# Cross-attention and feed-forward kernel: score banks that start from the negated row maxima, and sums in four column tiles

**Profile.** One profiled execution on the slowest core, in us unless ns is written; L12 is line 12 of the kernel. 1 busy time (PEld: TensorE's weight loads), 2 busy tenths in 40 slices (PEclk: granted clock), 3 DMA queues, 4 the chain that ended last, 5 costly groups with the idle time before them and its releaser, 6 DMA issues.

```text
span 1383.9 us, 20473 instructions
## 1 busy us (share of the span) xinstructions
PE 1361.6 (98%) x7984; PEld 768.8 (56%) x7984; DVE 689.4 (50%) x870; ACT 641.3 (46%) x776; POOL 958.1 (69%) x485
## 2 busy tenths in 40 slices
PE   7999999999999999999999999999999999999998
PEld 3345555555554555555555555555555657887876
DVE  5445555455554545554555455545555554454532
ACT  3334545455454445444455454545547453324242
POOL 1018889988998998899889988998899671110100
PEclk9999999999999999999999999999999999999999
DMA  5240001000100010001000100100230120201000
GB/s 156 77 147 1 17 17 48 16 17 17 48 16 17 17 55 16 17 23 44 22 17 26 39 17 16 49 16 17 61 120 24 69 85 9 76 26 67 0 16 16
DMA packets 54996, 53.81 MB, mean 39 GB/s; under 512 B 13745, under 2 KB 41332, under 8 KB 54900
## 3 DMA queue, kind: packets, MB, share of 16 engines
q1 hardware_dynamic: 49044, 47.39, 11.1%
q10 hardware_dynamic: 5856, 5.11, 1.2%
HBM read 34.79 MB, written 17.56 MB: 38 GB/s over the span
## 4 chain that ended last, share of the span: by engine, by line
PE 96%; ACT 1%; DMA 1%; DVE 1%; issue 1%; SPq 0%; DVEq 0%; ACTq 0%
PE ps_o L1424 28%; PE ps_s L1411 28%; PE ps_x L1285 9%; PE ps_x L1520 7%; PE ps_s L1520 4%; PE ps_o L1343 4%; PE ps_s L1492 3%; PE ps_o L1360 2%; PE ps_s L1270 2%; PE ps_o L1332 2%; PE ps_o L1334 2%; PE ps_s L1272 2%; PE ps_x L1290 1%; PE ps_x L1302 1%; ACT hf L919 1%
## 5 line engine op out<-in xcount | busy, mean ns | idle before, releaser
L666 POOL TENSOR_TENSOR acc<-acc,prob 128x1024 f32<-128x1024 f32 x342 | 814.7, 2382 | 81.3 <-ACT prob L865 39.4
L1030 DVE TENSOR_REDUCE mxh<-ps_x 128x2 f32<-128x1024 f32 x375 | 459.7, 1226 | 455.8 <-PE ps_x L1285 455.8
L865 ACT ACTIVATE prob<-ps_s,keybias 128x1024 f32<-128x1024 f32 x416 | 440.8, 1111 | 264.3 <-PE ps_s L1411 251.3
L1424 PE MATMUL ps_o<-prob,vp 128*64 128x512 f32 x1664 | 402.9, 605 | 1.0 <-DMA vp<-v_scratch 1.0
L1424 PEld LDWEIGHTS ps_o<-prob,vp 128*64 128x64 f32 x1664 | 100.9, 136 | 190.5 <-issue 186.4
L1285 PE MATMUL ps_x<-kh,qh 64*128 64x512 f32 x750 | 169.3, 445 | 2.1 <-DVE mxh L1030 1.4
L1411 PE MATMUL ps_s<-qh,kh 64*128 64x512 f32 x832 | 167.4, 397 | 0.0
L1411 PE MATMUL ps_s<-ql,kh 64*128 64x512 f32 x832 | 165.7, 391 | 0.0
L1411 PE MATMUL ps_s<-shift,one_sel 64*128 64x512 f32 x832 | 165.3, 389 | 0.0
L1411 PE MATMUL ps_s<-qh,kl 64*128 64x512 f32 x832 | 164.9, 390 | 0.0
L666 POOL TENSOR_TENSOR acc<-prob 128x1024 f32<-128x1024 f32 x32 | 76.2, 2380 | 118.0 <-issue 91.2
(11 more groups left out here) (163 smaller groups left out, 1222.6 us busy)
## 6 DMA issues: line engine op xcount, KB each, us to landing
rb<-r_scratch SPq DMA_DIRECT2D x64, 128.0 KB, 3.0
o_scratch<-o_sb SPq DMA_DIRECT2D x32, 256.0 KB, 2.0
otb<-o_scratch SPq DMA_DIRECT2D x4, 2048.0 KB, 7.9
v_scratch<-vsb SPq DMA_DIRECT2D x13, 512.0 KB, 3.2
vp<-v_scratch SPq DMA_DIRECT2D x8, 832.0 KB, 5.0
xs<-in_x SPq DMA_DIRECT2D x4, 512.0 KB, 6.9
xres<-in_x ACTq DMA_DIRECT2D x1, 2048.0 KB, 9.4
out<-obuf SPq DMA_DIRECT2D x8, 256.0 KB, 2.1
```

The lines of the kernel that those rows point to most:

```text
L666: gp.tensor_tensor(a, so_far, term, ALU.add).then_inc(sums_p, 1)
L865: act.activation(prob[:, slot(u, s), :, :], ps_s[s % S_BUFS][:, :, :], ACT.Exp, bias=keybias[:, kt:kt + 1], scale=SCALE).then_inc(p_made, 1)
L1030: dve.reduce_max(mxh[:, :, i // MXF, i % MXF], ps[:, :, 0:MXW], AX.X).then_inc(x_free, 1)
L1424: last = pe.matmul(ps_o[qb % 2][rows(g), :], vp[u][:, kt, rows(g)], prob[:, slot(u, s), g, :], start=(kt == 0), stop=(kt == KT - 1))
```

**Starting point.**

| what | value |
|---|---|
| median of 3 runs | 1384.93 us (1384.82 to 1385.68) |
| the profiled execution, its own time | 1385.69 us |
| span of its trace | 1383.9 us |
| TensorE matmul busy | 1361.6 us, 98% |
| VectorE busy | 689.4 us, 50% |
| ScalarE busy | 641.3 us, 46% |
| GpSimd busy | 958.1 us, 69% |
| chain that ended last, TensorE's share | 96% |

**Reference program.**

```python
def xattn(x, context, ...):                      # x: 2048 x 256, context: 1601 x 192
    x = layer_norm(x, g_norm)
    q, (k, v) = x @ Wq, split(context @ Wkv)     # 16 heads x 64
    k, v = concat(null_k, k), concat(null_v, v)
    sim = einsum('hid,hjd->hij', q, k) * 64 ** -0.5
    attn = softmax(where(mask, sim, -max))
    return layer_norm(einsum('hij,hjd->hid', attn, v) @ Wout, g_out)

x = x + xattn(layernorm(x), ctx, ...)
x = x + ffn(layernorm(x), k0, k1, k2, s0, s1, s2)  # three layers of weights +1 and -1
```

**Modification.** Each score bank is first filled with the negated row maxima, and the three score passes accumulate onto them. ScalarE fills bank 0, VectorE bank 1, each by a copy of 128x1024 elements. For that the negated maxima are stored to DRAM and read back into all 128 partitions. The fourth pass of TensorE and its selecting matrix go. The sums over keys use four column tiles of 32 columns with 256 queries each in place of two of 64 columns with 512 queries, and the last key tile of each block is summed by TensorE instead of GpSimd. The cycles of the side work are set anew.

```diff
+SW = QW // 2
-BY_TENSOR = {QB * PAIRS - 1: (11, 12)}
+BY_TENSOR = {b: (12,) for b in range(QB * PAIRS - 1)} | {QB * PAIRS - 1: (11, 12)}
-K_AT, Q_AT, MX_AT, L_AT, C_AT = (3, 5, 6, 8), (11, 12, 16, 19), (23, 4, 10, 17), (9, 15, 22, 2), (17, 18)
+K_AT, Q_AT, MX_AT, L_AT, C_AT = (4, 5, 6, 10), (11, 14, 18, 19), (22, 3, 9, 16), (9, 15, 22, 2), (17, 18)
-HEAD_SA = 6
+HEAD_SA = 8
...
-        one_sel = sb("one_sel", [P, P], F32R)
-        shift = [sb(f"shift{r}", [P, QW], F32R) for r in range(2)]
+        shift = [sb(f"shift{r}", [P, 2, QW]) for r in range(2)]
...
# SyncE
+            def store_shift(n, qb):
                 b = blocks(n, qb)
                 sp.wait_ge(row_made, b + 1)
+                sp.dma_start(m_dram[n, qb].rearrange("g (t w) -> (g t) w", w=P), rowbuf[qb % 2][:, :]).then_inc(shift_stored, 16)
+
+            def spread_shift(n, qb):
+                b = blocks(n, qb)
+                sp.wait_ge(shift_stored, 16 * (b + 1))
                 if b >= 2:
-                    sp.wait_ge(s_made, KT * (b - 1))
-                for g in range(2):
-                    sp.dma_start(shift[qb % 2][g * HD:g * HD + 1, :].bitcast(F32),
-                                 rowbuf[qb % 2][4 * g:4 * g + 4, :].bitcast(F32)).then_inc(shift_set[qb], 16)
+                    for r in range(S_BUFS):
+                        sp.wait_ge(seeded[r], steps_of_bank(r, b - 1))
+                sp.dma_start(shift[qb % 2][:, :, :], m_dram[n, qb].unsqueeze(0).broadcast_to([P, 2, QW])).then_inc(shift_set[qb], 16)
...
# ScalarE
+            def seed(n, s):
+
+                qb, kt = s // KT, s % KT
+                if kt < S_BUFS:
+                    act.wait_ge(shift_set[qb], 16 * (n + 1))
+                if n or s:
+                    act.wait_ge(p_made, STEPS * n + s + 1)
+                else:
+                    act.wait_ge(x_free, HEAD_X)
+                act.activation(ps_s[0][:, :, :], shift[qb % 2][:, :, :], ACT.Copy).then_inc(seeded[0], 1)
...
                         act.activation(prob[:, slot(u, s), :, :], ps_s[s % S_BUFS][:, :, :], ACT.Exp,
                                        bias=keybias[:, kt:kt + 1], scale=SCALE).then_inc(p_made, 1)
+                    if c < CYCLES - 1:
+                        seed(n, 2 * c + 2)
+                    elif not last:
+                        seed(n + 1, 0)
...
# VectorE
+            def seed(n, s):
...
+                if n or s > 1:
+                    dve.wait_ge(p_made, STEPS * n + s + 1)
...
+                dve.tensor_copy(ps_s[1][:, :, :], shift[qb % 2][:, :, :]).then_inc(seeded[1], 1)
...
                     for j, job in plan[c]["post"]:
                         maxima(j, job, pair, ps_x)
+                    if c < CYCLES - 1:
+                        seed(n, 2 * c + 3)
+                    elif not last:
+                        seed(n + 1, 1)
                     if last and c == C_AT[0]:
                         add_four(n, u, 2)
...
# TensorE
             def sums(ps, n, qb):
 
-                pe.wait_ge(sums_p, sums_until(blocks(n, qb) + 1))
-                for g in range(2):
-                    last = pe.matmul(ps[rows(g), :], ones[:, :], acc[qb % 2][:, g, :], start=True, stop=True)
+                b = blocks(n, qb)
+                terms = [prob[:, slot(n % 2, KT * qb + kt), :, :] for kt in BY_TENSOR.get(b, ())] + [acc[qb % 2]]
+                for i, term in enumerate(terms):
+                    if i == len(terms) - 1:
+                        pe.wait_ge(sums_p, sums_until(b + 1))
+                    for q in range(4):
+                        cols = slice(q % 2 * SW, (q % 2 + 1) * SW)
+                        last = pe.matmul(ps[quarter(q), 0:SW], ones[:, 0:32], term[:, q // 2, cols], start=(i == 0), stop=(i == len(terms) - 1))
                 last.then_inc(y_job_made, 1)
...
-                pe.wait_ge(p_made, STEPS * n + s + 1)
-                if kt == 0:
-                    pe.wait_ge(shift_set[qb], 32 * (n + 1))
-                for left, cols, right, moved in ((kh[u], ks, qh[u], qs), (kl[u], ks, qh[u], qs), (kh[u], ks, ql[u], qs),
-                                                 (one_sel, slice(0, P), shift[qb % 2], slice(0, QW))):
+                pe.wait_ge(seeded[s % S_BUFS], CYCLES * n + s // 2 + 1)
+                for left, right in ((kh[u], qh[u]), (kl[u], qh[u]), (kh[u], ql[u])):
                     for g in range(2):
-                        last = pe.matmul(ps_s[s % S_BUFS][:, g, :], left[rows(g), cols], right[rows(g), moved],
-                                         start=(left is kh[u] and right is qh[u]), stop=(left is one_sel))
+                        last = pe.matmul(ps_s[s % S_BUFS][:, g, :], left[rows(g), ks], right[rows(g), qs],
+                                         start=False, stop=(right is ql[u]), skip_group_check=True)
                 last.then_inc(s_made, 1)
```

More of the change, by code:

```diff
@@ L155, in sums_of @@
     order = [kt for kt in range(KT) if kt not in BY_VECTOR.get(b, ()) + BY_TENSOR.get(b, ())]
-    return order + ["D"] if b in BY_VECTOR and b not in BY_TENSOR else order
+    return order + ["D"] if b in BY_VECTOR and b < QB * PAIRS - 1 else order
 def sums_until(b):
@@ L166, in freed_by, with sums_job, steps_of_bank @@
     return sums_until(b) + max(sums_of(b).index(kt), 1)
+def sums_job(plan, dn, qb):
+    return next(y for at in plan for y, job in at["spare"] if job == ("L", dn, qb))
+def steps_of_bank(r, b):
+    return (KT * b + 1 - r) // 2
 def plan_chain():
@@ L188, in rows, with quarter @@
     return slice(HD * g, HD * g + HD)
+def quarter(q):
+    return slice(32 * q, 32 * q + 32)
 def xattn_ffn_kernel(nc, x, ctx_in, mask, g_norm, null_kv, wq, wkv, wout, g_out, k0, k1, k2, s0, s1, s2, out):
@@ L194, in xattn_ffn_kernel @@
     s_dram = nc.dram_tensor("s_scratch", [PAIRS, QB, 2, QW], F32, kind="Internal").ap()
+    m_dram = nc.dram_tensor("m_scratch", [PAIRS, QB, 2, QW], F32, kind="Internal").ap()
     r_dram = nc.dram_tensor("r_scratch", [PAIRS, QB, 2, QW], F32, kind="Internal").ap()
@@ L230, in xattn_ffn_kernel @@
         mx = sb("mx", [P, 2, HD])
-        rowbuf = [sb(f"rowbuf{r}", [8, P], F32R) for r in range(2)]
-        one_sel = sb("one_sel", [P, P], F32R)
-        shift = [sb(f"shift{r}", [P, QW], F32R) for r in range(2)]
+        rowbuf = [sb(f"rowbuf{r}", [8, P]) for r in range(2)]
+        at["shift"] = at[""]
+        shift = [sb(f"shift{r}", [P, 2, QW]) for r in range(2)]
         s8, r8 = sb("s8", [P, 8]), sb("r8", [P, 8])
-        s_sb, rb = sb("s_sb", [P, QW]), sb("rb", [P, QW])
+        s_sb, rb = sb("s_sb", [P, SW]), sb("rb", [P, QW])
         o_sb = [sb(f"o_sb{r}", [P, QW]) for r in range(2)]
@@ L290, in xattn_ffn_kernel @@
         wo_sb = sb("wo_sb", [P, PAIRS, DIM], region="spent")
+        at["sum"] = at["spent"]
         hf = [sb(f"hf{r}", [P, QW], region="spent") for r in range(2)]
@@ L305, in xattn_ffn_kernel @@
         otb = sb("otb", [P, PAIRS, QW], region="late")
-        at["sum"] = at["late"]
         acc_d = sb("acc_d", [P, 2, QW], region="sum")
-        fT = [sb(f"fT{m}", [P, QW], region="late") for m in range(DC)]
+        fT = [sb(f"fT{m}", [P, QW], region="shift") for m in range(DC)]
         assert at["late"] <= nc.sbuf_usable_end, (at["late"], nc.sbuf_usable_end)
@@ L361, in xattn_ffn_kernel @@
         k_hi, k_lo, q_hi, q_lo = sem("k_hi"), sem("k_lo"), sem("q_hi"), sem("q_lo")
-        shift_set = [sem(f"shift_set{qb}") for qb in range(QB)]
+        shift_stored, shift_set = sem("shift_stored"), [sem(f"shift_set{qb}") for qb in range(QB)]
+        seeded = [sem(f"seeded{r}") for r in range(S_BUFS)]
         mx_made, row_made = sem("mx_made"), sem("row_made")
@@ L493, in store_v, with set_shift @@
                              vsb[kt % 2][:, :].rearrange("p (r d) -> p r d", d=P)).then_inc(v_stored[kt % 2], 16)
-            def set_shift(n, qb):
+            def store_shift(n, qb):
                 b = blocks(n, qb)
                 sp.wait_ge(row_made, b + 1)
+                sp.dma_start(m_dram[n, qb].rearrange("g (t w) -> (g t) w", w=P), rowbuf[qb % 2][:, :]).then_inc(shift_stored, 16)
+            def spread_shift(n, qb):
+                b = blocks(n, qb)
+                sp.wait_ge(shift_stored, 16 * (b + 1))
                 if b >= 2:
-                    sp.wait_ge(s_made, KT * (b - 1))
-                for g in range(2):
-                    sp.dma_start(shift[qb % 2][g * HD:g * HD + 1, :].bitcast(F32),
-                                 rowbuf[qb % 2][4 * g:4 * g + 4, :].bitcast(F32)).then_inc(shift_set[qb], 16)
+                    for r in range(S_BUFS):
+                        sp.wait_ge(seeded[r], steps_of_bank(r, b - 1))
+                sp.dma_start(shift[qb % 2][:, :, :], m_dram[n, qb].unsqueeze(0).broadcast_to([P, 2, QW])).then_inc(shift_set[qb], 16)
+            def set_shift(n, qb):
+                store_shift(n, qb)
+                spread_shift(n, qb)
             def store_sums(n, qb):
@@ L507, in store_sums @@
                 for g in range(2):
```

(56 more changed lines are left out.)

**Effect.** The kernel now needs 1.3% less time.

| | before | after |
|---|---|---|
| median | 1385.31 us (1384.82 to 1385.82) | 1367.61 us (1365.37 to 1370.36) |
| span of the profiled execution | 1383.9 us | 1365.4 us |
| TensorE matmul busy | 1361.6 us | 1321.9 us |
| VectorE, ScalarE, GpSimd busy | 689, 641, 958 us | 919, 824, 883 us |

The change is faster: ratio 0.9873, 95% interval 0.9854 to 0.9892. That is 17.7 us, where 36 us had been forecast, and 1367.61 us lies inside the range.

What follows compares the result with a forecast made beforehand. TensorE was taken to bound the attention loop; 40 to 45 us gained over eight pairs, less some 5 to 8 us in the last pair, gave 1349 us, range 1325 to 1380 us.

Steps and rivals of the forecast that it cites:

- Its price of the plain cycle: Attention loop: each of a pair's twelve cycles without side work gains about 0.1 us, from 4.39 to 4.2 to 4.3 us.
- TensorE binds: Attention loop: TensorE's instructions fill nearly the whole chain of waits, over 208 cycles of two key tiles.
- a cycle loses 0.46 us of work: TensorE in each loop cycle: dropping the shift pair from both key tiles saves 0.23 us apiece, 96 us in all.
- a ring around the seeds: Score banks in the loop: refilling must wait until the exponential has read the bank, so a cycle takes 4.2 to 4.3 us.
- ScalarE's ring: ScalarE in each cycle: scores to exponential 1.13 less 0.23, exponentials 2.12, seed 1.06, handing over 0.1 to 0.2 us.
- a ring through VectorE: VectorE in each cycle: two maxima of 1226 ns, a seed of about 1.1 us and the shared maxima bank's turn.
- a pair gains 5 to 6 us: Each of eight pairs: twelve cycles gain about 0.1 us, fourteen with side work 0.2 to 0.4 us; 40 to 45 us over all.
- the price of sixteen small matmuls: Cycles with sums: they gain least of the 0.2 to 0.4 us, since sixteen small matmuls replace four.
- the time ahead of the loop: Stretch from kernel start to the attention loop: the prediction names no loss or gain there.
- VectorE's long jobs delay seeds in the last pair by 5 to 8 us: Last pair: seeds wait behind VectorE's long jobs, taking some 5 to 8 us off the gain.
- The slower side: Every cycle: seeds and handovers take about 4.6 us, GpSimd's jitter stops TensorE; about 1400 us, chance of slower 0.13.

**Why the forecast had the direction right and the gain twice too large.**

**Main cause.** The change takes 0.46 us of TensorE's work out of each of 208 cycles, 96 us in all, and gains 17.7 us. The largest loss is a wait: the two maxima jobs of a cycle write one double bank of PSUM, the memory that takes TensorE's results, and the second has to wait until VectorE has reduced the first. With each reduction cut from 1.23 to 0.69 us (over half the columns, which leaves half the keys out of the maxima) the changed kernel took 1332.3 us, 35.3 us less. The seeds, the copies that fill the score banks, are not needed for this loss: with the fourth pass simply left out of the old kernel, and no seed anywhere, the kernel took 1344.9 us, only 40.6 us less, and a plain cycle (one without side work) went from 4.39 to 4.20 us; with short reductions as well it went to 3.93 us, the whole 0.46. In the last pair the left-out pass gained nothing, for TensorE stood still there for 4.68 us, until block 0's outputs had come back from DRAM, and for 2.86 us behind an exponential. Another 23 us went to what came with the change: TensorE's summing of a tile in each block, two jobs in one cycle, the first seeds, and a seed stuck behind a long VectorE job near the end.

**The step that failed.** The forecast had counted most of the 96 us as lost and still promised 36 us. Its price of the plain cycle was not what failed. Three terms of its sum were: seven pairs were to gain 35 to 42 us and gained 27.3; nothing was to be lost ahead of the loop, and 4.0 us were; and the last pair was to end between 1 us faster and 3 us slower, and ended 4.8 us slower. The points below take them one by one.

**That TensorE binds and that a cycle loses 0.46 us of work: right.** The distance from one score pair to the next is 0.23 us in all traces.

**That a ring around the seeds limits the plain cycle to 4.2 to 4.3 us: the size was near, the reason wrong.** The ring was this: scores, two exponentials, then the seed that must wait for them, then the next scores. The cycle measured 4.19 us. But with VectorE's seed left out it stayed at 4.18 to 4.23 us, with ScalarE's left out too, and with no seed at all it was 4.20 us. That the forecast hit the size was luck. ScalarE's ring itself was sized nearly right: 4.10 us in the last pair's cycles without maxima jobs, and 3.45 to 3.80 us there without its seed. It lies just under the limit that counted. The forecast did name the turn of the shared maxima bank, but only as a link of a ring through VectorE. The turn sits inside every cycle with two full maxima jobs: 0.6 us from the maxima job to its reduction, 1.23 us of reduction and 0.05 us of handing over, against 1.7 us of work that TensorE now has in between, and 0.1 us for the restart. No work at the end of a cycle hides that.

**That a pair gains 5 to 6 us, of it 0.2 to 0.4 us in each of fourteen cycles with side work and least in those with sums: 4.0 us measured.** Cycles with a keys projection gained 0.20 us (5.79 to 5.59), the low end; with short reductions they fell to 5.30 us, as the full saving asks. Cycles with sums alone gained 0.39 us (5.38 to 4.99), the most and not the least, although TensorE had one more tile to sum. Their second maxima job has no wait, since the first is the short one over the last 66 keys, and four column tiles do a tile of probabilities in 0.46 us where two need 0.86, by the 0.43 us a pair of matmuls with 64 columns. So the price of sixteen small matmuls was feared for nothing. What the forecast left out is that the fourteen cycles hold sixteen jobs: two cycles of each pair have both a sums job and a turning of maxima, and the second job waits for ScalarE's copy of the first. Before, these four jobs took 19.94 us in four cycles; now two doubled cycles of 6.17 and 5.89 us and two plain ones of 4.19 us take 20.44 us. With a cycle for each job a pair took 124.5 in place of 125.75 us, so that this cost about 1.2 us a pair, which brings the measured 4.0 us up to the forecast's 5 to 6. Apart from this, the tile that TensorE sums cost 1.7 us a pair: with all adds on GpSimd a pair took 125.75 in place of 127.47 us.

**A term that the forecast put at nothing, the time ahead of the loop: 4.0 us.** A table load of 1.28 us and a seed of 1.0 us now stand one behind the other ahead of the first scores, which start 2.4 us behind the maxima job ahead of them in place of 0.3: 2.1 us. Two more maxima jobs were moved there; with them back in the loop it began 1.1 us earlier. The last 0.8 us are not explained. TensorE comes back from 1.93 us of idling at a granted clock of 0.50, and the first cycle takes 5.06 us.

**That VectorE's long jobs delay seeds in the last pair by 5 to 8 us: the mechanism right, its price right, the balance wrong.** One seed waited behind them, TensorE idled 4.92 us and ran at half clock behind it; that cycle alone lost 7.2 us. But the forecast had set against it a gain as large as in the other pairs. Of the last pair's cycles six had no maxima jobs and took 3.9 us in the kernel before; five of them now took 4.10 us, ScalarE's ring, and one 4.42 us. The pair ended 4.8 us slower. Issuing the first seed ahead of the table load and cutting VectorE's job in three gave 1359.75 us, 7.9 us of these two ends back.

**The slower side, a ring of 4.6 us and GpSimd's jitter: did not come.** GpSimd did hold TensorE up where pairs fell to 119 us, and in the last pair with all adds on it and each side job in its own cycle, where a wait of 5.49 us stands in the trace.

**What stays open.** The 40.6 us of the left-out pass less the changed kernel's 17.7 us leave 23 us. The parts measured alone are 8 us (first seed and VectorE's long job), 11 us (all adds on GpSimd) and 1.2 us a pair, some 9 us (own cycles); they overlap with what four column tiles gained, and that was not run by itself. Why the job behind a stop starts 0.1 us later than in a stream is not shown either.

**What to carry to other kernels.**

Before counting work taken from the binding engine, write down every buffer that it refills inside one cycle and compare the time to drain it with the work between the two fills; the shorter work may already be below it, and work elsewhere in the cycle hides nothing. A new short job on an engine's queue inherits the longest job ahead of it, so look for long jobs in the few stretches that differ from the steady loop. Hand work to the engine with the margin, stretch by stretch: here GpSimd had room for the twelfth add in seven pairs and not in the eighth.

**What the runs showed of the hardware that was not expected.**

- A stop of TensorE cost more than the wait. After 0.17 us of waiting for the maxima bank the job behind the maxima job began 0.43 us after it, where it was 0.33 us in a stream without stops, and both are lost in each such cycle.
- Going from 64-row tiles to 64-column tiles and back once more in a cycle cost about 0.35 us (a sums cycle went from 4.99 to 5.36 us with the same work in another order).
- Behind idle stretches of TensorE of 1.93 and 4.92 us the granted clock was 0.50. A wait of 1.39 us once stood 1.5 us ahead of a slow stretch too (granted clock 0.52, eight value matmuls 3.60 us in place of 1.94), but a wait of the same length at 96.7 us in the kernel before had a granted clock of 1.00 behind it, so that the length of the wait alone does not decide it.
- Four column tiles of 32 with 256 queries each take 0.46 us for 1024 columns of float32 probabilities; two tiles of 64 with 512 queries take 0.86 us for as many, by the 0.43 us from one pair of value matmuls to the next.
